# Experts' inner layer computed transposed from a copied weight buffer, and all loops written out, in a fused attention and mixture-of-experts kernel

### Which function is being tuned?

```python
xn = layer_norm(x, gamma, beta)
Q, K, V = xn @ WQ.T + bQ, xn @ WK.T + bK, xn @ WV.T + bV     # 16 heads of 64
gate = silu(xn @ Wg.T + bg)
h = alpha[:, :, None] * h + k[:, :, None] * v[:, None, :]    # per token and head
o = q @ h
x1 = layernorm(x + x + (o * gate) @ WO.T + bO)

shared = (silu(x1 @ sw1) * (x1 @ sw2)) @ sw3                 # 128 -> 256 -> 128
w, idx = top_k(softmax(x1 @ rw + rb), 2); w = w / sum(w)
expert[e] = (silu(x1 @ ew1[e]) * (x1 @ ew2[e])) @ ew3[e]     # 128 -> 256 -> 128
out = layernorm(x1 + shared + sum over the two picked of w * expert[e])
```

### What does the change do?

All hardware loops (`Fori`) become Python loops, so that every iteration is laid down as instructions of its own. In the expert stage the up projection is turned round: the expert's 128x512 up weights are copied by ScalarE into `up_now` (two buffers), and four matmuls take 128 columns of them each as stationary with `xT` moving, so that the hidden layer comes out transposed. VectorE writes the product straight into `hT`; the transposes of `eh` and their copies are gone. ScalarE, which now picks the expert's up weights, reads the packed table too. The first fence shows one of the loops; the others change alike.

```diff
--- before.py
+++ after.py
...
@@ -380,7 +380,7 @@
 
             group(0, 0, first=True)
             for half in range(HALVES):
-                with pe.Fori(half * CH + (half == 0), half * CH + CH) as g:
+                for g in range(half * CH + (half == 0), half * CH + CH):
                     group(half, g)
             pe.wait_ge(xnT_done, G + 1)
             x1_transposes(G - 1)
...
@@ -858,15 +858,15 @@
 
         phase = ctx.enter_context(ExitStack())
         xs = sb("xs", [P, RING, ROW])
-        xT, eh = sb("xT", [P, 2, P]), sb("eh", [P, 2, FF])
-        act1, hT = sb("act1", [P, 2, FF]), sb("hT", [P, 2, MH, P])
+        xT, up_now = sb("xT", [P, 2, P]), sb("up_now", [P, 2, 2 * FF])
+        act1, hT = sb("act1", [P, 2, MH * P]), sb("hT", [P, 2, MH, P])
         ye = sb("ye", [P, RING, P])
         ps_x, ps_up, ps_h, ps_out = [ps_t, ps_s], [ps_qg, ps_kv], ps_a, [ps_o, ps_y]
 
         xs_loaded, y_sent = ([sem(f"{n}{u}") for u in range(RING)] for n in ("xs_loaded", "y_sent"))
-        xsT_ready, xsT_done, up_ready, act_done, eh_done = (sem(n) for n in (
-            "xsT_ready", "xsT_done", "up_ready", "act_done", "eh_done"))
-        hT_ready, hT_done, down_ready, ye_done = (sem(n) for n in ("hT_ready", "hT_done", "down_ready", "ye_done"))
+        xsT_ready, xsT_done, up_ready, act_done, up_copied = (sem(n) for n in (
+            "xsT_ready", "xsT_done", "up_ready", "act_done", "up_copied"))
+        hT_done, down_ready, ye_done = (sem(n) for n in ("hT_done", "down_ready", "ye_done"))
 
 
 
@@ -875,6 +875,11 @@
         def nth(i, u):
 
             return (i - u) * (16 // RING) + 16
+
+        def experts_of_ring(engine, j, tiles):
+
+            packed = engine.value_load(tile_pack[0:1, bass.ds(j, 1)], min_val=0, max_val=(1 << EBITS * RING) - 1)
+            return [engine.snap((packed >> (EBITS * k)) & (NEXP - 1), min_val=0, max_val=NEXP - 1) for k in range(tiles)]
 
         def slots_of(engine, body):
             def several(j):
@@ -882,7 +887,7 @@
                     body(j * RING + (LAG + k), (LAG + k) % RING)
 
             several(0)
-            with engine.Fori(1, TILES // RING) as j:
+            for j in range(1, TILES // RING):
                 several(j)
 
         def bank(t):
@@ -913,23 +918,14 @@
                 pe.wait_ge(xsT_done, at_least(i - 1))
                 pe.transpose(ps_x[u % 2][:, 0, :], xs[:, u, 0:P], ident[:]).then_inc(xsT_ready, 1)
 
-            def experts_of_ring(j, tiles):
-
-                packed = pe.value_load(tile_pack[0:1, bass.ds(j, 1)], min_val=0, max_val=(1 << EBITS * RING) - 1)
-                return [pe.snap((packed >> (EBITS * k)) & (NEXP - 1), min_val=0, max_val=NEXP - 1) for k in range(tiles)]
-
-            def rows_up(i, u, e):
+            def rows_up(i, u):
                 pe.wait_ge(xsT_done, i + 1)
-                pe.wait_ge(eh_done, at_least(i - 1))
-                pe.matmul(bank(ps_up[u % 2]), xT[:, u % 2, :], up_sb[:, e].rearrange("p w f -> p (w f)"), start=True, stop=True)\
-                  .then_inc(up_ready, 1)
-
-            def hidden_T(i, u):
-                pe.wait_ge(eh_done, i + 1)
+                pe.wait_ge(up_copied, i + 1)
                 pe.wait_ge(hT_done, at_least(i - 1))
-                for m in range(MH):
-                    last = pe.transpose(bank(ps_h[u % 2])[:, P * m:P * m + P], eh[:, u % 2, P * m:P * m + P], ident[:])
-                last.then_inc(hT_ready, 1)
+                for f in range(2 * MH):
+                    last = pe.matmul(bank(ps_up[u % 2])[:, P * f:P * f + P], up_now[:, u % 2, P * f:P * f + P], xT[:, u % 2, :],
+                                     start=True, stop=True)
+                last.then_inc(up_ready, 1)
 
             def rows_down(i, u, e):
                 pe.wait_ge(hT_done, i + 1)
@@ -939,23 +935,20 @@
                 last.then_inc(down_ready, 1)
 
             rows_T(0, 0)
-            first = experts_of_ring(0, LAG)
-            rows_up(0, 0, first[0])
+            rows_up(0, 0)
             rows_T(1, 1)
-            rows_up(1, 1, first[1])
+            rows_up(1, 1)
             rows_T(2, 2)
-            hidden_T(0, 0)
             def several(j):
-                experts_of = experts_of_ring(j, RING) + experts_of_ring(j + 1, LAG)
+                experts_of = experts_of_ring(pe, j, RING)
                 for k in range(RING):
                     i, u = j * RING + (LAG + k), (LAG + k) % RING
-                    rows_up(i, u, experts_of[k + LAG])
+                    rows_up(i, u)
                     rows_T(i + 1, (u + 1) % RING)
-                    hidden_T(i - 1, (u - 1) % RING)
                     rows_down(i - LAG, (u - LAG) % RING, experts_of[k])
 
             several(0)
-            with pe.Fori(1, TILES // RING) as j:
+            for j in range(1, TILES // RING):
                 several(j)
 
         @block.scalar
@@ -967,34 +960,38 @@
 
             def silu(i, u):
                 act.wait_ge(up_ready, i + 1)
-                act.wait_ge(eh_done, at_least(i - 1))
+                act.wait_ge(hT_done, at_least(i - 1))
                 act.activation(act1[:, u % 2, :], bank(ps_up[u % 2])[:, 0:FF], ACT.Silu).then_inc(act_done, 1)
 
-            def hidden_T(i, u):
-                act.wait_ge(hT_ready, i + 1)
-                act.wait_ge(down_ready, at_least(i - 1))
-                act.activation(hT[:, u % 2].rearrange("p m t -> p (m t)"), bank(ps_h[u % 2])[:, 0:FF], ACT.Copy).then_inc(hT_done, 1)
-
+            def weights(i, u, e):
+                act.wait_ge(up_ready, at_least(i - 1))
+                act.activation(up_now[:, u % 2, :], up_sb[:, e].rearrange("p w f -> p (w f)"), ACT.Copy).then_inc(up_copied, 1)
+
+            first = experts_of_ring(act, 0, LAG + 1)
+            weights(0, 0, first[0])
             rows_T(0, 0)
+            weights(1, 1, first[1])
             silu(0, 0)
             rows_T(1, 1)
+            weights(2, 2, first[2])
             silu(1, 1)
             rows_T(2, 2)
-            hidden_T(0, 0)
-
-            def slot(i, u):
-                rows_T(i + 1, (u + 1) % RING)
-                hidden_T(i - 1, (u - 1) % RING)
-                silu(i, u)
-
-            slots_of(act, slot)
+
+            for j in range(TILES // RING):
+                experts_of = experts_of_ring(act, j, RING)[LAG + 1:] + experts_of_ring(act, j + 1, LAG + 1)
+                for k in range(RING):
+                    i, u = j * RING + (LAG + k), (LAG + k) % RING
+                    rows_T(i + 1, (u + 1) % RING)
+                    weights(i + 1, (u + 1) % RING, experts_of[k])
+                    silu(i, u)
 
         @block.vector
         def _(dve):
             def hidden(i, u):
                 dve.wait_ge(act_done, i + 1)
-                dve.wait_ge(hT_ready, at_least(i - 1))
-                dve.tensor_tensor(eh[:, u % 2, :], act1[:, u % 2, :], bank(ps_up[u % 2])[:, FF:2 * FF], ALU.mult).then_inc(eh_done, 1)
+                dve.wait_ge(down_ready, at_least(i - 1))
+                dve.tensor_tensor(hT[:, u % 2].rearrange("p m t -> p (m t)"), act1[:, u % 2, :], bank(ps_up[u % 2])[:, FF:2 * FF],
+                                  ALU.mult).then_inc(hT_done, 1)
 
             hidden(0, 0)
             hidden(1, 1)
...
```

More of the change, by code:

```diff
@@ L212, in _ @@
             group(0)
-            with sp.Fori(1, G - 1) as g:
+            for g in range(1, G - 1):
                 group(g)
@@ L461, in _ @@
             group(0, first=True)
-            with act.Fori(1, G) as g:
+            for g in range(1, G):
                 group(g)
@@ L565, in _ @@
             group(0, first=True)
-            with pool.Fori(1, G) as g:
+            for g in range(1, G):
                 group(g)
@@ L840, in _ @@
                     group(0, half, first=True)
-                with dve.Fori(half * CH + (half == 0), half * CH + CH) as g:
+                for g in range(half * CH + (half == 0), half * CH + CH):
                     group(g, half)
@@ L1045, in pairs_of @@
                 body(u, u)
-            with engine.Fori(1, G // 2) as j:
+            for j in range(1, G // 2):
                 for u in range(2):
@@ L1054, in middle @@
             if G > 4:
-                with engine.Fori(1, G // 2 - 1) as j:
+                for j in range(1, G // 2 - 1):
                     for u in range(2):
```

### Where does the old version spend its time?

The page is one execution under the profiler, slowest core; times in us unless marked ns, Lnnn a source line. Parts: engine busy times, 40 slices in busy tenths (PEclk is TensorE's granted clock), DMA queues, the critical chain, the costliest instruction groups (busy, mean ns, idle before and its releaser), DMA issues. The chain is left out here.

```text
span 1729.0 us, 49254 instructions
## 1 busy us (share of the span) xinstructions
PE 1560.9 (90%) x18603; PEld 1094.6 (63%) x18604; DVE 964.9 (56%) x2432; ACT 407.9 (24%) x903; POOL 866.1 (50%) x1051
## 2 busy tenths in 40 slices
PE   5999999998999899999999999999945989898886
PEld 3777666676767677676767676676732555555453
DVE  6566555565656465666656566565652333333487
ACT  1121112121212212121212212122212444443211
POOL 5445454545555455546556454555451444444455
PEclk9999999999999999999999999999976999999998
DMA  4000000000000100000010000000021222222343
GB/s 177 2 20 12 24 15 20 15 20 15 20 30 10 28 12 23 15 20 15 22 31 10 26 11 24 14 20 15 20 79 44 63 65 63 62 65 60 102 165 136
DMA packets 58000, 68.70 MB, mean 40 GB/s; under 512 B 10176, under 2 KB 42306, under 8 KB 57568
## 3 DMA queue, kind: packets, MB, share of 16 engines
q1 hardware_dynamic: 48480, 46.16, 8.9%
q0 software_dynamic: 8480, 17.13, 3.1%
q10 hardware_dynamic: 864, 2.63, 0.4%
HBM read 37.74 MB, written 28.66 MB: 38 GB/s over the span
## 5 line engine op out<-in xcount | busy, mean ns | idle before, releaser
L486 POOL TENSOR_TENSOR qd<-q_sb,q_decay 128x512 f32<-128x512 f32 (+3 forms) x516 | 429.8, 863 | 448.5 <-ACT q_sb L419 442.1
L419 ACT ACTIVATE q_sb<-ps_qg,bq_sb 128x512 f32<-128x512 f32 x129 | 88.6, 687 | 709.8 <-PE ps_qg L243 709.8
L1019 POOL DMA_INDIRECT y_dram<-ye,xs x136 | 133.6, 982 | 179.7 <-DVE ye L1008 133.6
L772 DVE TENSOR_TENSOR att<-ps_a,mask 128x512 int32<-128x512 int32 x256 | 164.7, 685 | 58.7 <-PE ps_a L269 58.7
L252 PEld LDWEIGHTS ps_kv<-wv_sb,xnT 128*128 128x128 f32 x1032 | 125.5, 191 | 88.3 <-DVE kd L601 87.8
L783 DVE SCALAR_TENSOR_TENSOR state<-state,pw,ps_s 64x256 f32<-64x256 f32 x256 | 122.5, 478 | 104.4 <-PE ps_s L287 102.6
L613 DVE TENSOR_TENSOR v_sb<-ps_kv,bv_sb 128x512 f32<-128x512 f32 x129 | 89.0, 690 | 143.6 <-PE ps_kv L252 143.6
L539 POOL DMA_INDIRECT xs_dram<-erows,slot x128 | 126.0, 984 | 69.0 <-issue 34.8
L243 PE MATMUL ps_qg<-xnT,wq_sb 128*128 128x512 f32 x258 | 154.6, 683 | 1.0 <-issue 1.0
L269 PE MATMUL ps_a<-qd,kd 64*32 64x96 f32 (+3 forms) x8192 | 146.4, 243 | 8.1 <-issue 8.1
L601 DVE SCALAR_TENSOR_TENSOR kd<-ps_kv,bk_sb,k_decay 128x512 f32<-128x512 f32 x129 | 96.6, 749 | 93.6 <-PE ps_kv L247 93.1
(11 more groups left out here) (178 smaller groups left out, 2192.8 us busy)
## 6 DMA issues: line engine op xcount, KB each, us to landing
xs<-xs_dram SPq DMA_DIRECT2D x144, 66.0 KB, 1.8
state<-y_dram SPq DMA_DIRECT2D x16, 512.0 KB, 3.7
x_in<-x SPq DMA_DIRECT2D x17, 256.0 KB, 3.2
x_res<-x SPq DMA_DIRECT2D x16, 256.0 KB, 2.8
x_dram<-erows SPq DMA_DIRECT2D x16, 256.0 KB, 2.6
kbar<-x_dram SPq DMA_DIRECT2D x16, 256.0 KB, 3.9
out<-v_sb SPq DMA_DIRECT2D x16, 256.0 KB, 2.1
xs_dram<-pad SPq DMA_DIRECT2D x39, 66.0 KB, 1.9
```

The costliest lines, as they stand in the source:

```text
L486: last = pool.tensor_tensor(qd[a][:, u], q_sb[:, u, :, BL * a:P], decay, ALU.mult)
L772: dve.tensor_tensor(att[:, h].bitcast(I32), ps_a[h][:].bitcast(I32), mask[:].unsqueeze(1).to_broadcast([P, NB, P]), ALU.bitwise_and)\
L1019: pool.indirect_dma_start(out=y_dram, out_offset=bass.IndirectOffsetOnAxis(xs[:, v, P:P + 1].bitcast(U32), 0), in_=ye[:, v, :], in_offset= ...
```

### How long did it take before?

| | before |
|---|---|
| time, median of three | 1726.72 us |
| profiled execution, its time and its span | 1731.05 us, 1729.0 us |
| TensorE (PE) busy | 1560.9 us, 90% of the span |
| VectorE (DVE), GpSimd (POOL), ScalarE (ACT) busy | 964.9, 866.1, 407.9 us |
| k projection, one 512-column matmul a pass, 129 passes (L247), PE busy | 138.3 us |
| v projection, four 128-column matmuls a pass, 129 passes (L252), PE busy | 144.9 us |
| instructions executed; moved by the instruction queue | 49,254; 2.69 MB |
| expert stage, ScalarE: `xT` copy, `hT` copy, `silu` (L966, L976, L971), mean | 277, 383, 380 ns |

### Did it help?

The kernel now needs 2.8% less time.

The changed kernel takes 1678.0 us (median of four runs, 1675.9 to 1680.2) where the kernel before, on the same chip, takes 1726.6 us. The ratio is 0.972, with a 95% interval from 0.970 to 0.974: faster by 48.6 us. The profiled execution has a span of 1676.7 us, 52.3 us less than before.

The account below looks back on a forecast made before the run. The prediction took TensorE to bound the attention stage. From 1726.7 us it took 92 for attention's turns and 8 for the last stage, and added 38 for the expert stage: 1665 us, between 1625 and 1710.

Parts of the forecast that it names:

- TensorE's own loop turn in attention: Attention stage: TensorE bounds it and idles where a hardware loop starts its next group; written out, -92 us.
- The size of that gain: Attention stage: each of 14 turns written out returns 4.6 us of idle time and 2 us of clock, -92 us.
- the idle time of a turn: Attention stage: 75 us of TensorE idle time are 5 us for each of 15 turns; 4.6 us returned at 14.
- The tile of the turned-round layer: Expert stage: up projection bound to ScalarE, 2.22 us a cycle against 2.07 us a tile before.
- The reading of the table on ScalarE: Expert stage: 1 us per ring, making a tile 2.35 us and the stage 38 us longer over 136 tiles.
- The last stage: Last stage of the kernel: its loop turns six times; writing it out gives an estimated -8 us.
- The two mis-sized terms: Attention's loop turns, forecast at -92 us, and the expert stage, forecast at +38 us over 136 tiles.
- The way to a slower kernel: Expert stage at half clock, about 1 us more a tile, half the turns' gain missing: near 1850 us; slower: 0.09.

### Why the forecast of a faster kernel was right, and which terms of it were mis-sized

**The main cause: TensorE's own loop turn in attention.** I had argued that TensorE bounds that stage and loses time only where its hardware loop starts the next group. That holds. With the one loop of TensorE in attention written out and nothing else changed, the kernel took 1666.8 us instead of 1727.4, and attention ended at the same microsecond as in the fully changed kernel, 63 us earlier than before. The waits of the kernel before, from 100 to 1200 us, show the turns themselves (us, times, longest):

```profile
PE ps_t L261 <- issue: 39.8, 13, 3.3
PE ps_a L269 <- issue: 8.1, 6, 2.1
PE ps_t L261 <- POOL qd L486: 0.4, 1, 0.4
```

In the changed kernel this is what is left in the same stretch:

```profile
PE ps_t L261 <- POOL qd L486: 9.5, 15, 0.7
```

TensorE's two loops of seven and eight groups jump back 6 + 7 = 13 times, and there are 13 idle stretches of 3.1 us, in which TensorE waited for nothing that the profile shows. Where the first loop ends and the code runs on into the second, the same matmul waited only for GpSimd, as everywhere in the changed kernel:

```profile
654.48 0.66 PE L261 MATMUL ps_t<-ident,kd 128*128 128x128 f32 x4 [0.42 <-POOL qd L486]
```

So the time goes where the loop jumps back. The trace of the kernel before also shows the fetching of instructions there: at each of the 13 jumps a packet of the instruction queue starts within 0.5 us of the start of the idle stretch and takes 0.9 to 1.4 us. The pages show how many packets (and MB) the queue moved in all, in the kernel before (first fence) and with TensorE's loop alone written out (second):

```profile
q8 instruction: 164, 2.69, 0.7%
```

```profile
q8 instruction: 138, 2.26, 0.6%
```

But each of these packets is over 1.8 us or more before TensorE goes on, and what fills that time stays open. The Trainium skill, "Runtime: NRT & Kernel Launch", section "Instruction fetch mechanics", says that prefetch is sequential and that a taken branch to a target outside the current window stalls until it is fetched. By that rule written-out code is free of such stalls, and the trace agrees: from 100 to 1190 us TensorE is busy 1081 of 1090 us. The Trainium skill, "Advanced Engine Details and Errata", section "Control Flow Timing", prices a branch at 51 to 108 ns; the turn here took 3.1 us, so the branch by itself is not the price.

**The size of that gain was wrong: I wrote -92 us, it was -63 us.** The term that was mis-sized is the idle time of a turn: I had put 14 turns at 4.6 us idle and 2 us of clock each, and there are 13 turns, at 3.0 us and 1.8 us. I had spread 75 us of idle time, read between 100 and 1300 us, over 15 turns. But the last pass of attention started at 1260.3 us, and from 1260 to 1300 us TensorE was busy only 14.3 us, since it then waited for the last group's normalisation and routing. These 26 us of idle time and their low clock (0.68) are no loop turns, and the change leaves them. From 100 to 1190 us the idle time was 45 us before and 9 us after. The waits for nothing visible, 39.8 us in 13 places and a further 8.1 us in six places just behind them, less the 9.5 - 0.4 us of waits for GpSimd that came in their stead, are 39 us. The remaining 24 us are then the clock, 0.97 before and 1.00 after over that stretch. The records bear this out: 1044.7 us busy for 14,762 of them before and 1081.2 us for 15,631 after are 70.8 and 69.2 ns each, an estimated 24 us for the records before. From 164 to 172 us the granted clock was 1.00; TensorE then stood still for 3.2 and 2.0 us at a turn, and from 176 to 182 us it worked at 0.50 (1.2 GHz, the lower of its two levels).

**The tile of the turned-round layer was right: 2.22 us forecast, 2.24 us measured.** Its parts (up matmuls, from the transpose to the row copy, from there to the weight copy, the weight copy, the hand-over to TensorE) were 0.97, 0.31, 0.23, 0.63 and 0.10 us, where I had 1.0, 0.31, 0.22, 0.63 and 0.06, the last without a row behind it. The argument was that ScalarE's weight copy comes between the copy of the transposed rows and the up matmuls, so that TensorE waits for it in every tile. With ScalarE's two copies exchanged and nothing else, the tile fell to 1.63 us and the kernel from 1678.0 to 1613.9 us. So the copy's place in the order is the whole loss of the layer: with the copies exchanged the kernel is 34.5 us faster than the old layer with all loops written out (1648.4 us). With the copy where the change puts it, the layer costs 29.6 us beside written-out loops (1678.0 against 1648.4 us with the old layer) and 24.7 us with the loops kept (1752.1 against 1727.4 us).

**The reading of the table on ScalarE was wrong: I added 1 us per ring, it cost nothing.** The expert stage became 19 us longer, not 38 us (31 us longer than the old layer's with its loops written out too, 316.8 against 285.9 us). ScalarE sits idle 1.10 us in each tile until the transpose is there, and the reading fits into that idle time: between the first and the last up matmul lie 308 us, which over 137 steps are 2.25 us each, beside the steady 2.24 us, with no turn to be seen. In the kernel with the copies exchanged, where ScalarE idles only 0.6 us a tile, ScalarE stood still at the same place of each ring, 13.6 us in 16 waits, of which an estimated 4 us reached TensorE. That this is the reading of the table is inferred from its place in the program. It is a real cost that was hidden by the wait which the change itself had made.

**The last stage came out as forecast**, -8 us against -7.7 us measured, and with all loops written out around the old layer it was 6.9 us shorter. But I had given no working for the -8 us, so the match shows little about the step. The two mis-sized terms, 29 us too much gain and 19 us too much loss, pulled against each other, and that was luck: the total of 1665 us came within 13 us of 1678.0. Some 4 us of the 13 are that the profiled executions lie 52.3 us apart and the medians 48.6 us.

**The way to a slower kernel did not come about.** I had feared that TensorE, idle a quarter of each tile, would be held at the lower clock. In the expert stage it was busy 38 of 50 us, and its clock was 1.00 from 1260 to 1566 us (2.4 GHz, the upper of its two levels). It was low where idle time came in long pieces: 0.60 from 1200 to 1260 us, between the stages, where TensorE was busy 17.9 of 60 us.

### What carries over to other kernels?

Look at the turns of the bounding engine's own loop first: one engine's loop written out may bring most of what there is (here 60.6 of 79.0 us), and in that stage the others' loops can stay. Before idle time is divided among the places it is blamed on, cut the window so that it holds nothing else. When an engine off the critical path is given new work, ask where in its order the work stands: a copy that needs nothing new should be issued before the wait for data that has yet to come, not behind it.

### What did the runs show of the hardware that was not expected?

Narrow float32 matmuls with a weight load each are hardly slower than the wide one. In the kernel with the copies exchanged eight weight loads took 0.97 us, under the matmul records, and the transpose followed 0.99 us after the start of the up projection; the one wide matmul (two records of 512 columns) kept the transpose back 0.96 us.

Where an engine reads the packed table of expert numbers into its registers, it stood still for about a microsecond: 1.0 us on TensorE with the loops written out around the old layer, 0.85 us on ScalarE with its two copies exchanged. No run took the reading out alone, so that it is the cause is inferred from its place. In the changed kernel, where ScalarE idles 1.10 us a tile, no such pause is seen.
